# Expert slots of 128 tokens: one up product of 256 columns for the high and low rows, summed by VectorE, and gathers moved ahead of scatters

## The chip, the core and the metric

The kernel runs on one core of a Trainium2 chip. Its time is the device time of one execution in microseconds (us), and a version is judged by the median of several runs. TensorE multiplies matrices into PSUM, VectorE and ScalarE work on SBUF and PSUM, GpSimd (called POOL in the profile) works on SBUF and issues the indirect DMAs, and SyncE (SP) issues the plain DMAs. Each engine takes its own instructions in the order of the program; semaphores order the engines among each other.

## What is computed

The reference is one transformer layer on 2 sequences of 2048 tokens with 256 features: a modulated layer norm, attention of 16 heads, a second modulated layer norm, and a feed-forward layer of 8 experts, of which each token takes one. Only the last part is touched:

```python
logits = einsum('bsd,de->bse', h, Wg) + bg
expert_idx = argmax(logits, axis=-1)
a = gelu(einsum('bsd,edh->bseh', h, W1) + b1, approximate=False)   # 256 -> 1024
y = einsum('bseh,ehd->bsed', a, W2) + b2                           # 1024 -> 256
x = x + gb * take_along_axis(y, expert_idx)                        # the token's own expert
```

## The kernel before, in words

The stages run one after the other: projections, attention, a mixing stage that chooses each token's expert and scatters its normalized row into a region of that expert, and `stage_experts`, the last. There the 4096 tokens are worked on in 23 slots. The 16 first (`WIDE`) have 256 tokens (`NB` = 2 tiles of 128), the 7 others, 16 to 22, have one tile of 128: `TILES` has the number of tiles of a slot, `FIRST` their sum before it.
All products of fp32 numbers are made of fp16 pairs: weights `w1p`, `w2p` and rows `hp`, `gp2` hold a high half (index 0) and a low half (index 1), and a product is high x high + high x low + low x high. In the up product (`up`, line 1830) a slot goes through 8 chunks of 128 hidden columns (`FC`), each with 2 halves of the depth (`KC`) and 3 such products; two chunks (`Q`) fill one PSUM bank, of which `ps_1` has 5 (`NB1`), and a slot 4 banks (`NQ`).

A slot `i` goes through the engines so:

- TensorE: `up(i)`, then the transposition of the next slot's rows (`turn_in(i + 1)`, line 1814), then the down product of the slot before (`down(i - 1)`, bias at line 1846, weights at 1853, 24 products of 256 columns for a tile). Before `up(i)` it waits for `x_lo`, the low half of the slot's rows.
- ScalarE, for each of the 4 banks: two Gelus of 128 columns each out of PSUM into `ge` (line 1885), then the high half of `gp2` from `ge` for both (line 1888). After the fourth, the high half of the next slot's rows (`high_in`, line 1873).
- VectorE: the four low halves of `gp2` (`low`, line 1910), then `turned_in(i + 1)` (the token numbers, line 1900, and the low half of the next slot's rows, line 1902, which releases `up(i + 1)`), `prepare(i)` (lines 1922 to 1932: the token index and the gate of each row), and `output(i - 1)`: for each tile the product with the gate (line 1942) and the sum with the gathered rows `xg` (line 1947), which waits for their gather.
- GpSimd: for each tile an indirect DMA with a small instruction `hold` (line 1766) in front. `gather(i)` (line 1773) fetches the tokens' rows into `xg`, after `prepare(i)`; `scatter(i - 1)` (line 1783) writes the output rows, after `output(i - 1)`. In the loop the scatter comes first. `prepare(i)` waits for the scatters of slot `i - 2`, whose index buffer it writes again.
- SyncE loads the rows and the bias of a slot two slots ahead (lines 1297 and 1305).

In the trace, `ps` is `ps_1`; `ge`, `xg` and the gate lie in a buffer that it calls `vall`, and `gp2` lies in one called `early`.

Of the kernel before, what the change touches and what calls it, by code (L numbers as in the profile page):

```python
# [9 lines left out]
ALU = mybir.AluOpType  # L10
ACT = mybir.ActivationFunctionType
AX = mybir.AxisListType

P = 128
B, S, D, H = 2, 2048, 256, 16
HD = D // H
KC = D // P
# [14 lines left out]
WIDE = NTOK // TS  # L32
# [1666 lines left out]
def stage_experts(nc, g):  # L1699
    with ExitStack() as ctx:  # L1700
# [28 lines left out]
            sem("y_done"), sem("y_copied"))  # L1729
        y_out = [sem(f"y_out{i}") for i in range(2)]  # L1730
        xg_in = [sem(f"xg_in{i}") for i in range(2)]
        steps, holds = sem("steps5"), sem("holds")
        numbered, prepared, y_ready, xg_set = sem("numbered5"), sem("prepared"), sem("y_ready5"), sem("xg_set")

# [8 lines left out]
        with nc.Block() as block:  # L1743
# [16 lines left out]
            @block.gpsimd  # L1760
            def _(gp):
                def hold(earlier):

                    if earlier:
                        gp.wait_ge(holds, earlier)
                    nc.gpsimd.tensor_tensor(held[:, 1:2], held[:, 0:1], held[:, 0:1], ALU.add).then_inc(holds, 1)  # L1766

                def gather(i):

                    gp.wait_ge(prepared, i + 1)  # L1770
                    for n in range(TILES[i]):
                        hold(2 * FIRST[i] + n)
                        nc.gpsimd.indirect_dma_start(
                            out=xg[:, i % 2, n, :], out_offset=None, in_=g.x1_rows,
                            in_offset=bass.IndirectOffsetOnAxis(ap=index[:, i % 2, n:n + 1], axis=0),
                            bounds_check=last, oob_is_err=False).then_inc(xg_in[i % 2], 16)

                def scatter(i):

                    for n in range(TILES[i]):  # L1780
                        gp.wait_ge(y_ready, FIRST[i] + n + 1)
                        hold(2 * FIRST[i] + TILES[i] + n)
                        nc.gpsimd.indirect_dma_start(
                            out=g.out.rearrange("b s d -> (b s) d"),
                            out_offset=bass.IndirectOffsetOnAxis(ap=index[:, i % 2, n:n + 1], axis=0),
                            in_=ys[:, i % 2, n, :], in_offset=None,
                            bounds_check=last, oob_is_err=False).then_inc(y_out[i % 2], 16)

                last = gp.to_reg(NTOK - 1)
                nc.gpsimd.memset(b2s[:], 0.0).then_inc(zeroed, 1)  # L1790
                nc.gpsimd.memset(one3[:], 0.0).then_inc(ones_set, 1)
                gp.wait_ge(ones_set, 1)
                nc.gpsimd.memset(one3[0:3], 1.0).then_inc(ones_set, 1)
                nc.gpsimd.memset(xg, 0.0).then_inc(xg_set, 1)
                nc.gpsimd.memset(held[:], 0.0).then_inc(xg_set, 1)
                gp.wait_ge(xg_set, 2)
                for i in range(SLOTS):
                    if i:
                        scatter(i - 1)
                    gather(i)  # L1800
                scatter(SLOTS - 1)
                for u in range(2):
                    gp.wait_ge(y_out[u], 16 * sum(TILES[u::2]))

            @block.tensor
            def _(pe):
                def turn_in(i):

                    pe.wait_ge(h_in[i % 2], (i // 2 + 1) * 32)
                    if i:  # L1810
                        pe.wait_ge(x_lo, i)
                    for n in range(TILES[i]):
                        for k in range(KC):
                            mm = nc.tensor.transpose(ps_x[:, k, n * P:(n + 1) * P],  # L1814
                                                     ht[:, i % 2, n, k * P:(k + 1) * P], g.const[:, C_ID:C_ID + P])
                    mm.then_inc(x_turned, 1)

                def up(i):
                    e = pe.value_load(g.expert[i:i + 1, 0:1], min_val=0, max_val=E - 1)
                    pe.wait_ge(x_lo, i + 1)  # L1820
                    for f in range(FC):
                        bank = i * NQ + f // Q
                        if i == 0 and f == FC // 2:
                            turn_in(1)
                        if f % Q == 0 and bank >= NB1:
                            pe.wait_ge(g_done, (bank - NB1 + 1) * Q)
                        cols = slice(f * P, (f + 1) * P)
                        for k in range(KC):
                            for w, h in ((0, 0), (0, 1), (1, 0)):
                                mm = nc.tensor.matmul(ps_1[:, bank % NB1, f % Q, 0:TILES[i] * P],  # L1830
                                                      g.w1p[:, bass.ds(e, 1), w, k, cols].rearrange("p a n -> p (a n)"),
                                                      hp[:, i % 2, h, k, 0:TILES[i] * P], start=(k == 0 and w == 0 and h == 0),
                                                      stop=(k == KC - 1 and w == 1))
                        if f % Q == Q - 1:
                            mm.then_inc(f_done, 1)

                def down(i):

                    e = pe.value_load(g.expert[i:i + 1, 0:1], min_val=0, max_val=E - 1)
                    if i == 0:  # L1840
                        pe.wait_ge(b2_set, 1)
                        pe.wait_ge(g.w2_in, 16 * E)
                    for n in range(TILES[i]):
                        if i:
                            pe.wait_ge(y_copied, FIRST[i - 1] + n + 1)
                        nc.tensor.matmul(ps_y[:, n, 0:D], one3[:],  # L1846
                                         b2s[:, bass.ds(e, 1), :].rearrange("s a n -> s (a n)"),
                                         start=True, stop=False)
                        for f in range(FC):
                            if n == 0 and f % Q == 0:  # L1850
                                pe.wait_ge(g_lo, i * NQ + f // Q + 1)
                            for h, w in ((0, 0), (0, 1), (1, 0)):
                                mm = nc.tensor.matmul(ps_y[:, n, 0:D], gp2[:, i % 2, h, f, n * P:(n + 1) * P],  # L1853
                                                      g.w2p[:, bass.ds(e, 1), w, f, :].rearrange("p a n -> p (a n)"),
                                                      start=False, stop=(f == FC - 1 and h == 1))
                        mm.then_inc(y_done, 1)

                turn_in(0)
                pe.wait_ge(ones_set, 2)
                for i in range(SLOTS):  # L1860
                    up(i)
                    if 0 < i < SLOTS - 1:
                        turn_in(i + 1)
                    if i:
                        down(i - 1)
                down(SLOTS - 1)

            @block.scalar
            def _(act):
# [7 lines left out]
                for i in range(SLOTS):  # L1877
                    w = TILES[i] * P
                    for q in range(NQ):
                        if i:  # L1880
                            act.wait_ge(g_lo, (i - 1) * NQ + q + 1)
                        bank = i * NQ + q
                        act.wait_ge(f_done, bank + 1)
                        for f in range(q * Q, (q + 1) * Q):
                            nc.scalar.activation(ge[:, f, 0:w], ps_1[:, bank % NB1, f % Q, 0:w], ACT.Gelu, bias=b1c[:, i % 2, f:f + 1],  # L1885
                                                 scale=scale_of(S_UP)).then_inc(g_done, 1)
                        act.wait_ge(g_done, i * FC + (q + 1) * Q)
                        nc.scalar.activation(gp2[:, i % 2, 0, q * Q:(q + 1) * Q, 0:w], ge[:, q * Q:(q + 1) * Q, 0:w], ACT.Copy,  # L1888
                                             scale=scale_of(S_G)).then_inc(g_hi, 1)
                        if i == 0 and q == NQ // 2 - 1:  # L1890
                            high_in(1)
# [4 lines left out]
            def _(v):  # L1896
                def turned_in(i):
# [3 lines left out]
                    v.wait_ge(x_hi, i + 1)  # L1901
                    nc.vector.scalar_tensor_tensor(hp[:, u, 1, :, 0:w], ps_x[:, :, 0:w], scale_of(S_H), hp[:, u, 0, :, 0:w],  # L1902
                                                   ALU.mult, ALU.subtract).then_inc(x_lo, 1)

                def low(i, first=0, end=NQ):
                    w = TILES[i] * P
# [48 lines left out]
                for i in range(SLOTS):  # L1955
# [2 lines left out]
                        turned_in(1)  # L1958
                        low(0, NQ // 2)
                    else:  # L1960
                        low(i)
                        if i + 1 < SLOTS:
                            turned_in(i + 1)
                    prepare(i)
# [112 lines left out]
```

## Time and profile before

| | us |
|---|---|
| median of 3 runs | 1229.38 |
| lowest and highest | 1227.11, 1234.81 |
| the profiled execution | 1226.51 |
| its span, first to last instruction | 1224.8 |

The profile is of one execution. What lies around its span is 1.7 us. Times in the rows further on count from the start of the span. In it the expert stage starts at about 975 us and slot 16, the first of 128 tokens, at 1153.5 us; after the last scatter is issued, at 1216.8 us, some 8 us follow in which its transfer ends and the engines close the program.

### The profile page before, as it was taken

Reading aid. Unit: us, or ns where it says so; the run is one execution under the profiler, and the core shown is the slowest. Engines: PE = TensorE matmul, PEld = TensorE weight load, DVE = VectorE, ACT = ScalarE, POOL = GpSimd, SP = SyncE. Lnnn points to the kernel's source line nnn. Section 1 sums busy time; section 2 is a strip of 40 time slices with the busy share of each in tenths; the row PEclk is TensorE's granted clock in tenths of the full one; section 3 lists DMA queues with packets and bytes.
Section 4 is the critical chain, followed back from the end, with each engine's and each line's share of the span. In section 5 each row is a group of like instructions: output and inputs, shape, how many; then the busy total and the mean of one; then the engine's idle time right before and its main releaser. Section 6 shows DMA issues by size and latency. Waiting matters only on the chain. (4 is left out here: it accounts for less than half of the span.)

```text
span 1224.8 us, 26376 instructions
## 1 busy us (share of the span) xinstructions
PE 1116.2 (91%) x9355; PEld 550.8 (45%) x9355; DVE 942.1 (77%) x1571; ACT 873.4 (71%) x1774; POOL 524.3 (43%) x860
## 2 busy tenths in 40 slices
PE   7889679899999999999999999999899399999995
PEld 4545222232333333333333333232277289989874
DVE  5656899898898999999999999994088465666553
ACT  3675247688788888888888888888766177666663
POOL 3000125555556656655746731021038625544532
PEclk9999789899999999999999999999999599999998
DMA  9898131261552382471472442214067342222210
GB/s 305 270 362 172 52 56 51 93 146 60 157 116 95 110 181 76 143 172 53 156 170 72 126 89 63 77 37 115 22 206 261 135 145 69 70 70 73 63 42 2
DMA packets 107872, 144.86 MB, mean 118 GB/s; under 512 B 13205, under 2 KB 91417, under 8 KB 106526
## 3 DMA queue, kind: packets, MB, share of 16 engines
q1 hardware_dynamic: 102322, 130.56, 38.2%
q0 software_dynamic: 5280, 12.61, 3.1%
q8 instruction: 79, 1.29, 0.5%
q14 instruction: 47, 0.39, 0.1%
q10 hardware_dynamic: 144, 0.00, 0.0%
HBM read 78.15 MB, written 66.57 MB: 118 GB/s over the span
## 5 line engine op out<-in xcount | busy, mean ns | idle before, releaser
L1185 DVE TENSOR_REDUCE part<-ps_s 128x2 f32<-128x1024 f32 (+2 forms) x576 | 636.3, 1157 | 52.8 <-PE ps_s L1050 33.7
L1147 ACT ACTIVATE pr<-ps_w 128x512 f32<-128x512 f32 (+2 forms) x1152 | 579.0, 579 | 125.0 <-PE ps_w L1075 118.0
L1075 PE MATMUL ps_w<-qh,kh 53*128 53x512 f16 (+3 forms) x1280 | 331.6, 354 | 14.0 <-DMA qh<-mrow 5.4
L1095 PE MATMUL ps_o<-pr,vall 128*32 128x512 f32 (+3 forms) x2560 | 303.1, 547 | 0.3
L1050 PE MATMUL ps_s<-kh,qh 51*128 51x512 f16 (+3 forms) x1280 | 265.9, 359 | 29.8 <-DVE part L1185 23.5
L1075 PEld LDWEIGHTS ps_w<-qh,kh 53*128 53x128 f16 x1280 | 96.6, 94 | 268.0 <-ACT pr L1147 221.9
L1229 POOL TENSOR_SCALAR_AFFINE_SELECT pr<-pr 128x512 f32<-128x512 f32 x128 | 80.0, 635 | 189.7 <-ACT pr L1147 189.2
L1267 POOL TENSOR_SCALAR mod<-mod,ffn 128x256 f32<-128x256 f32 x128 | 118.1, 922 | 98.7 <-ACT pr L1147 97.1
L1885 ACT ACTIVATE vall<-ps,b1c,ffn 128x256 f32<-128x256 f32 (+1 forms) x184 | 86.5, 519 | 76.8 <-PE ps L1830 76.8
L1910 DVE SCALAR_TENSOR_TENSOR early<-vall,ffn,early 128x512 f16<-128x512 f32 (+1 forms) x92 | 62.5, 680 | 86.8 <-ACT early L1888 86.7
L1050 PEld LDWEIGHTS ps_s<-kh,qh 51*128 51x128 f16 x1280 | 65.8, 94 | 129.4 <-DVE part L1185 94.6
L1830 PE MATMUL ps<-hp,w1p 128*128 128x256 f16 (+1 forms) x1104 | 116.0, 259 | 2.9 <-DVE hp L1902 2.5
L1853 PE MATMUL ps_y<-w2p,early 128*128 x936 | 107.9, 273 | 0.0
L1830 PEld LDWEIGHTS ps<-hp,w1p 128*128 x1104 | 98.3, 98 | 18.9 <-issue 5.2
L1853 PEld LDWEIGHTS ps_y<-w2p,early 128*128 128x128 f16 x936 | 90.6, 98 | 11.1
L1095 PEld LDWEIGHTS ps_o<-pr,vall 128*32 128x32 f32 x2560 | 51.1, 108 | 84.7 <-issue 61.9
L1058 PE MATMUL ps_s<-mask_h,half_b 64*128 64x64 bf16 (+1 forms) x1024 | 70.8, 206 | 0.0
L1766 POOL TENSOR_TENSOR held<-held 128x1 f32<-128x1 f32 x78 | 16.4, 210 | 125.7 <-DVE ys L1947 111.4
L1058 PEld LDWEIGHTS ps_s<-mask_h,half_b 64*128 64x128 bf16 x1024 | 55.7, 96 | 17.6 <-issue 0.9
L1888 ACT ACTIVATE early<-vall,ffn 128x512 f16<-128x512 f32 (+1 forms) x92 | 60.4, 657 | 3.0
L883 PE MATMUL ps_q<-early,wqkv 128*128 128x512 f32 x128 | 57.0, 597 | 4.9 <-ACT early L749 4.9
L722 DVE SCALAR_TENSOR_TENSOR parts<-ps_q,scale,parts 128x512 f16<-128x512 f32 x32 | 23.5, 749 | 30.0 <-ACT parts L793 29.7
(233 smaller groups left out, 1106.3 us busy)
## 6 DMA issues: line engine op xcount, KB each, us to landing
sorted_h<-filler SPq DMA_DIRECT2D x34, 1028.0 KB, 6.0
w1p<-in_w_dram SPq DMA_DIRECT2D x8, 1024.0 KB, 8.8
w1p<-in_w SPq DMA_DIRECT2D x8, 1024.0 KB, 9.6
qk_rows<-parts SPq DMA_DIRECT2D x64, 128.0 KB, 4.8
mod<-in_w_dram SPq DMA_DIRECT2D x16, 512.0 KB, 5.0
mod<-in_w SPq DMA_DIRECT2D x16, 512.0 KB, 3.5
w_rows<-parts SPq DMA_DIRECT2D x16, 512.0 KB, 4.3
w2p<-w_rows SPq DMA_DIRECT2D x8, 1024.0 KB
```

The source lines that it names most:

```text
L1050: mm = nc.tensor.matmul(ps_s[:, buf, j // 2, at:at + n], qh[r % 2][row:row + R_MAX, j % 2, q0:q0 + P], kh[r % 2][row:row + R_MAX, j % 2, i ...
L1058: mm = nc.tensor.matmul(ps_s[:, buf, j // 2, at:at + P - first], g.half_b[row:row + 64, half, :], g.mask_h[row:row + 64, half * P:half * P ...
L1075: mm = nc.tensor.matmul(ps_w[:, bank, n * w:(n + 1) * w], kh[r % 2][row:row + R_ALL, j % 2, kb * P:(kb + 1) * P], qh[r % 2][row:row + R_AL ...
L1095: mm = nc.tensor.matmul(ps_o[HW * j:HW * (j + 1), col:CH], vall[b][:, kb, at:at + HW], pr[:, (r * NS + s) % NPR, j, col:CH], start=(kb == ...
L1147: nc.scalar.activation(pr[:, gs % NPR, j:j + h, col:CH], ps_w[:, n % NW, 0:h * w].rearrange("p (h q) -> p h q", h=h), ACT.Exp, scale=exp_s ...
L1185: nc.vector.tensor_reduce(into, ps_s[:, at % 2, :, 0:h * n].rearrange("p b (h k) -> p b h k", h=h), AX.X, ALU.max).then_inc(s_read, 1)
L1229: nc.gpsimd.affine_select(block_, block_, [[0, G], [1, P]], ALU.is_ge, 0.0, base=0, channel_multiplier=-1).then_inc(masked, 1)
L1267: nc.gpsimd.tensor_scalar(piece, piece, scale, None, ALU.mult).then_inc(split, 1)
L1830: mm = nc.tensor.matmul(ps_1[:, bank % NB1, f % Q, 0:TILES[i] * P], g.w1p[:, bass.ds(e, 1), w, k, cols].rearrange("p a n -> p (a n)"), hp[ ...
L1853: mm = nc.tensor.matmul(ps_y[:, n, 0:D], gp2[:, i % 2, h, f, n * P:(n + 1) * P], g.w2p[:, bass.ds(e, 1), w, f, :].rearrange("p a n -> p (a ...
L1885: nc.scalar.activation(ge[:, f, 0:w], ps_1[:, bank % NB1, f % Q, 0:w], ACT.Gelu, bias=b1c[:, i % 2, f:f + 1], scale=scale_of(S_UP)).then_i ...
L1910: nc.vector.scalar_tensor_tensor(gp2[:, i % 2, 1, at, 0:w], ge[:, at, 0:w], scale_of(S_G), gp2[:, i % 2, 0, at, 0:w], ALU.mult, ALU.subtra ...
```

## The change

In the slots of 128 tokens, the high weights are multiplied with the high and the low rows in one product of 256 columns, whose two halves stand side by side in the PSUM bank; the low weights are multiplied with the high rows into the first half, as before. A chunk takes 4 products where it took 6. VectorE adds the two halves of each bank (`whole_sum`, a reduction over the two) into a new SBUF tile `pre`, and ScalarE's Gelu reads `pre` in place of PSUM; it waits for the new semaphore `summed`. TensorE waits for the sum, where it waited for the Gelu, before it writes a bank again. On VectorE the sum of bank `q` stands ahead of the low half of bank `q - 1`, the first sum directly behind `output` of the slot before.

In all slots, GpSimd issues `gather(i)` ahead of `scatter(i - 1)`; the counts in `hold` follow the new order.

```diff
@@ -1729,6 +1729,7 @@
             sem("y_done"), sem("y_copied"))
         y_out = [sem(f"y_out{i}") for i in range(2)]
         xg_in = [sem(f"xg_in{i}") for i in range(2)]
+        pre, summed = sb("pre", [P, NQ, Q, P]), sem("summed")
         steps, holds = sem("steps5"), sem("holds")
         numbered, prepared, y_ready, xg_set = sem("numbered5"), sem("prepared"), sem("y_ready5"), sem("xg_set")
 
@@ -1769,7 +1770,7 @@
 
                     gp.wait_ge(prepared, i + 1)
                     for n in range(TILES[i]):
-                        hold(2 * FIRST[i] + n)
+                        hold(FIRST[i] + (FIRST[i - 1] if i else 0) + n)
                         nc.gpsimd.indirect_dma_start(
                             out=xg[:, i % 2, n, :], out_offset=None, in_=g.x1_rows,
                             in_offset=bass.IndirectOffsetOnAxis(ap=index[:, i % 2, n:n + 1], axis=0),
@@ -1779,7 +1780,7 @@
 
                     for n in range(TILES[i]):
                         gp.wait_ge(y_ready, FIRST[i] + n + 1)
-                        hold(2 * FIRST[i] + TILES[i] + n)
+                        hold(FIRST[i] + FIRST[min(i + 1, SLOTS - 1)] + TILES[min(i + 1, SLOTS - 1)] + n)
                         nc.gpsimd.indirect_dma_start(
                             out=g.out.rearrange("b s d -> (b s) d"),
                             out_offset=bass.IndirectOffsetOnAxis(ap=index[:, i % 2, n:n + 1], axis=0),
@@ -1795,9 +1796,9 @@
                 nc.gpsimd.memset(held[:], 0.0).then_inc(xg_set, 1)
                 gp.wait_ge(xg_set, 2)
                 for i in range(SLOTS):
+                    gather(i)
                     if i:
                         scatter(i - 1)
-                    gather(i)
                 scatter(SLOTS - 1)
                 for u in range(2):
                     gp.wait_ge(y_out[u], 16 * sum(TILES[u::2]))
@@ -1822,9 +1823,24 @@
                         bank = i * NQ + f // Q
                         if i == 0 and f == FC // 2:
                             turn_in(1)
-                        if f % Q == 0 and bank >= NB1:
+                        if f % Q == 0 and NB1 <= bank < NB1 + WIDE * NQ:
                             pe.wait_ge(g_done, (bank - NB1 + 1) * Q)
+                        elif f % Q == 0 and bank >= NB1:
+                            pe.wait_ge(summed, bank - NB1 - WIDE * NQ + 1)
                         cols = slice(f * P, (f + 1) * P)
+                        if TILES[i] == 1:
+                            for k in range(KC):
+                                nc.tensor.matmul(ps_1[:, bank % NB1, f % Q, :].rearrange("p (h t) -> p h t", h=2),
+                                                 g.w1p[:, bass.ds(e, 1), 0, k, cols].rearrange("p a n -> p (a n)"),
+                                                 hp[:, i % 2, :, k, 0:P], start=(k == 0), stop=False,
+                                                 skip_group_check=True)
+                                mm = nc.tensor.matmul(ps_1[:, bank % NB1, f % Q, 0:P],
+                                                      g.w1p[:, bass.ds(e, 1), 1, k, cols].rearrange("p a n -> p (a n)"),
+                                                      hp[:, i % 2, 0, k, 0:P], start=False, stop=(k == KC - 1),
+                                                      skip_group_check=True)
+                            if f % Q == Q - 1:
+                                mm.then_inc(f_done, 1)
+                            continue
                         for k in range(KC):
                             for w, h in ((0, 0), (0, 1), (1, 0)):
                                 mm = nc.tensor.matmul(ps_1[:, bank % NB1, f % Q, 0:TILES[i] * P],
@@ -1881,8 +1897,11 @@
                             act.wait_ge(g_lo, (i - 1) * NQ + q + 1)
                         bank = i * NQ + q
                         act.wait_ge(f_done, bank + 1)
+                        if TILES[i] == 1:
+                            act.wait_ge(summed, bank - WIDE * NQ + 1)
                         for f in range(q * Q, (q + 1) * Q):
-                            nc.scalar.activation(ge[:, f, 0:w], ps_1[:, bank % NB1, f % Q, 0:w], ACT.Gelu, bias=b1c[:, i % 2, f:f + 1],
+                            before = ps_1[:, bank % NB1, f % Q, 0:w] if TILES[i] > 1 else pre[:, q, f % Q, :]
+                            nc.scalar.activation(ge[:, f, 0:w], before, ACT.Gelu, bias=b1c[:, i % 2, f:f + 1],
                                                  scale=scale_of(S_UP)).then_inc(g_done, 1)
                         act.wait_ge(g_done, i * FC + (q + 1) * Q)
                         nc.scalar.activation(gp2[:, i % 2, 0, q * Q:(q + 1) * Q, 0:w], ge[:, q * Q:(q + 1) * Q, 0:w], ACT.Copy,
@@ -1901,6 +1920,15 @@
                     v.wait_ge(x_hi, i + 1)
                     nc.vector.scalar_tensor_tensor(hp[:, u, 1, :, 0:w], ps_x[:, :, 0:w], scale_of(S_H), hp[:, u, 0, :, 0:w],
                                                    ALU.mult, ALU.subtract).then_inc(x_lo, 1)
+
+                def whole_sum(i, q):
+
+                    bank = i * NQ + q
+                    v.wait_ge(f_done, bank + 1)
+                    if i > WIDE:
+                        v.wait_ge(g_done, ((i - 1) * NQ + q + 1) * Q)
+                    nc.vector.tensor_reduce(pre[:, q, :, :], ps_1[:, bank % NB1, :, :].rearrange("p f (h t) -> p f t h", h=2),
+                                            AX.X, ALU.add).then_inc(summed, 1)
 
                 def low(i, first=0, end=NQ):
                     w = TILES[i] * P
@@ -1958,7 +1986,14 @@
                         turned_in(1)
                         low(0, NQ // 2)
                     else:
-                        low(i)
+                        if TILES[i] == 1:
+                            whole_sum(i, 0)
+                            for q in range(1, NQ):
+                                whole_sum(i, q)
+                                low(i, q - 1, q)
+                            low(i, NQ - 1)
+                        else:
+                            low(i)
                         if i + 1 < SLOTS:
                             turned_in(i + 1)
                     prepare(i)
```

## Rows read from the trace of the kernel before

**Rows 1.** The page's first line.

```profile
span 1224.8 us, 26376 instructions
```

**Rows 2.** Two stretches: length, engines' busy time and instructions, granted clock, DMA share, GB/s.

```profile
990.00:1148.00 158.00, 157.68 (x1443) 141.40 (x1441) 100.03 (x242) 102.72 (x187) 73.88 (x114) 1.00 0.24 70
1170.00:1202.00 32.00, 30.21 (x300) 23.48 (x300) 17.07 (x55) 21.12 (x52) 10.21 (x16) 1.00 0.11 28
```

**Rows 3.** The chain that ended last, 1193 to 1203 us: start, us, what.

```profile
1194.11 4.21 PE ps L1830 x48
...
1202.08 1.03 PE ps L1830 x10
```

**Rows 4.** Line 1830 in slot 16, then slot 21: duration min/median/max ns, first and last start.

```profile
L1830 PE MATMUL ps<-hp,w1p x48: 219/219/228, 1153.5 to 1156.5; 128*128 128x128 f16 x48
L1830 PEldq FUSED_REGOPS  x25: 46/46/46, 1153.3 to 1156.4; - x25
...
L1830 PEldq FUSED_REGOPS  x32: 46/46/46, 1194.0 to 1198.0; - x32
```

**Rows 5.** Timeline of slot 21, ScalarE and VectorE: start, us, engine, line, operation.

```profile
1195.35 0.80 ACT L1885 ACTIVATE vall<-ps,b1c,ffn 128x128 f32<-128x128 f32 x2 [2.69 <-PE ps L1830]
...
1196.19 0.51 ACT L1888 ACTIVATE early<-vall,ffn 128x256 f16<-128x256 f32 x1
...
1196.73 0.48 DVE L1910 SCALAR_TENSOR_TENSOR early<-vall,ffn,early 128x256 f16<-128x256 f32 x1 [1.57 <-ACT early L1888]
...
1199.07 0.79 ACT L1885 ACTIVATE vall<-ps,b1c,ffn 128x128 f32<-128x128 f32 x2
...
1200.90 0.47 DVE L1902 SCALAR_TENSOR_TENSOR hp<-ps_x,ffn,hp 128x256 f16<-128x256 f32 x1
...
1202.38 0.42 DVE L1942 TENSOR_TENSOR ys<-ps_y,vall 128x256 f32<-128x256 f32 x1
1202.83 0.42 DVE L1947 TENSOR_TENSOR ys<-ys,vall 128x256 f32<-128x256 f32 x1
```

**Rows 6.** Groups by line and shape: busy us, mean ns of one, idle before.

```profile
L1185 DVE TENSOR_REDUCE part<-ps_s 128x2 f32<-128x768 f32 x64 | 60.3, 951 | 3.5 <-PE ps_s L1058 2.3
...
L1185 DVE TENSOR_REDUCE part<-ps_s 128x4 f32<-128x512 f32 x32 | 21.9, 685 | 5.0 <-PE ps_s L1058 4.2
...
L1888 ACT ACTIVATE early<-vall,ffn 128x256 f16<-128x256 f32 x28 | 14.2, 508 | 0.9
...
L1873 ACT ACTIVATE hp<-ps_x,ffn 128x256 f16<-128x256 f32 x7 | 3.2, 454 | 0.0
```

**Rows 7.** Timeline of slots 16 and 17: ScalarE, then VectorE, then TensorE.

```profile
1154.41 0.81 ACT L1885 ACTIVATE vall<-ps,b1c,ffn 128x128 f32<-128x128 f32 x2 [3.16 <-PE ps L1830]
...
1163.81 0.81 ACT L1885 ACTIVATE vall<-ps,b1c,ffn 128x128 f32<-128x128 f32 x2 [4.00 <-PE ps L1830]
...
1155.07 0.42 DVE L1947 TENSOR_TENSOR ys<-ys,vall 128x256 f32<-128x256 f32 x1
...
1163.65 0.42 DVE L1947 TENSOR_TENSOR ys<-ys,vall 128x256 f32<-128x256 f32 x1 [1.80 <-DMA vall<-x_rows,index]
1163.99 0.42 DVE L1942 TENSOR_TENSOR ys<-ps_y,vall 128x256 f32<-128x256 f32 x1
...
1162.88 3.21 PE L1830 MATMUL ps<-hp,w1p 128*128 128x128 f16 x48
```

**Rows 8.** Timeline of slot 22 and the end; last, DMA issues by line, us to landing.

```profile
1203.33 0.81 ACT L1885 ACTIVATE vall<-ps,b1c,ffn 128x128 f32<-128x128 f32 x2 [2.57 <-PE ps L1830]
...
1212.71 1.04 POOL L1773 DMA_INDIRECT vall<-x_rows,index  x1 [0.16 <-POOL held L1766]
...
1213.59 0.42 DVE L1942 TENSOR_TENSOR ys<-ps_y,vall 128x256 f32<-128x256 f32 x1 [2.72 <-PE ps_y L1853]
1214.94 0.42 DVE L1947 TENSOR_TENSOR ys<-ys,vall 128x256 f32<-128x256 f32 x1 [0.92 <-DMA vall<-x_rows,index]
...
vall<-x_rows,index POOLq DMA_INDIRECT x13, 2.8
```

## The prediction, made before the changed kernel was built

> **What bounds the kernel now.** I first asked where the change acts. Its product and its sums concern only the seven slots of 128 tokens, the last 60 us or so of a span of 1224.8 us [rows 1]; the 16 slots of 256 tokens keep their instructions, apart from the order of two Pool calls. The table by stage [rows 2] shows the wide stretch with TensorE busy 157.7 of 158 us at the full granted clock (1.00, so 2.4 GHz). Nothing there is changed on TensorE, so I leave that stretch at zero. The narrow stretch has TensorE at 30.2 of 32 us, ScalarE at 21.1 and VectorE at 17.1: nothing but TensorE looks full.
>
> The chain of waits [rows 3] follows TensorE from slot to slot: the up product of slot 21 starts at 1194.11 and that of slot 22 at 1202.08, a period of 7.97 us. So TensorE sets it, but its array does not. The view of the up line [rows 4] shows the same 48 products in two slots. In slot 16 they start from 1153.5 to 1156.5, 0.064 us apart, because their instructions had queued up behind the wide slot. In slot 21 they take 4.21 us, 0.088 us each [rows 3]. What keeps its pace in both is the address step of the sequencer: 32 steps in slot 21, 4.0 us over 31 gaps or 0.129 us each, and in slot 16, beside the faster products, 25 steps in 3.1 us, again 0.129. There are four in a 128-column chunk of the hidden layer, one for each new weight address (high or low weights, two halves of the depth), whether one product or two follow it.
>
> Now the order in time of slot 21 on the other engines [rows 5]. ScalarE starts its first Gelu at 1195.35, 1.24 us after the product, and the fourth pair at 1199.07: 1.24 us a pair. VectorE's last step towards the next slot's product ends at 1201.37, 0.7 us before that product. Behind it VectorE computes the gate and then the output (its two instructions at 1202.38 and 1202.83). Now that tail costs nothing: the first low half of a slot, at 1196.73, comes after 1.57 us of idle VectorE, waiting for ScalarE.
>
> **The change part by part.**
>
> *The product.* In each narrow slot 48 weight-and-product pairs become 32, half of them of 256 columns. The columns are the same (16x256 + 16x128 = 48x128). The weight addresses are the same four in a chunk, so I expect the same 32 address steps and the same 4.1 us: saving 0. The other end is that each removed pair is worth its 4.21/48 = 0.088 us [rows 3], 1.4 us a slot. I take 0, because the two halves of rows 4 have one step pace at two product paces. The Trainium skill ("TensorE: Matmul & The Clock Gate", Back-to-back issue gap) gives about 81 ns for a sustained pair of 128 columns, which would make the 16 pairs worth 1.3 us a slot; the 0.064 us of slot 16 and the step pace speak against it here.
>
> *The sums.* Four a slot are put on VectorE, each over a bank of 512 numbers in PSUM. The nearest row is the reduction of the attention stage over the same 512 numbers, 0.685 us [rows 6]; it writes 4 results and reads in order, the new one writes 256 and reads two strided halves. Lower end 0.62 (that row less the overlap with the next instruction), upper end twice the row, 1.37. I take 0.685: the same op, source and size.
>
> *Gelu from SBUF.* ScalarE now reads a tile in SBUF. Two rows of one shape and output differ in the source alone, 508 ns from SBUF and 454 ns from PSUM [rows 6]: 0.054 us more. It counts once for each pair of Gelus, since the conversion behind them waits for the last: 0.22 us a slot, between 0 and 0.22.
>
> *Where the first sum stands.* VectorE takes its work in order, and the first sum of a slot stands behind the gate and the output of the slot before. Behind it on VectorE stand the other sums and all low halves; ScalarE waits for it, and TensorE's next product waits for the end of ScalarE's four pairs and of VectorE's conversion. That closes a ring, all in rows 5: from first Gelu to the second output step 7.48 us (1195.35 to 1202.83); 0.34 until VectorE can take the next instruction (1163.65 to 1163.99, rows 7); 0.685 for the sum; 0.05 for the hand-over, an estimate by the 0.03 us between the end of the first conversion (1196.19 + 0.51) and its low half (1196.73); and 0.22 for the Gelus: **8.78 us** instead of 7.97. The product itself is no part of it: the bank is ready 1.24 us after its start, and the product starts some 2.4 us before that Gelu. The second sum starts when the second bank is there and ends before its Gelu. The third and fourth follow the low halves of the first and second pair: low half 1.38 us after its Gelu, 0.40 until the next, 0.735, which is 2.52 against the 2.48 us at which ScalarE would come; that costs a few hundredths. Bounds of the ring: 8.5 (0.62, no dearer Gelu) and, with 1.37, about 10.5, as each longer sum then also delays the third and fourth pairs.
>
> *The first narrow slots* [rows 7]. Slot 16: VectorE is through the output of slot 14 at 1155.07 + 0.34 = 1155.41, the sum and hand-over end at 1156.15, so Gelu starts there instead of at 1154.41. TensorE isn't held: it has two wide down products until 1162.88. The output of slot 15 then comes at 1156.15 + 0.22 + 7.03 = 1163.40, has two tiles (0.45 + 0.34 + 0.45 + 0.34) and lets VectorE go at 1164.98; the Gelu of slot 17 starts at 1165.72 instead of 1163.81, **+1.9 us**. The wait of 1.80 us for a gathered tile [rows 7] goes, since that gather now comes earlier, but it lies on the part of VectorE that slot 17 waits for only through this sum; it is counted here. From slot 17 to 22 five rings of 8.78 give 1165.72 + 43.9 = 1209.6 instead of 1203.33 [rows 8]: **+6.3 us**. Slot 22's own Gelus add 0.22.
>
> *Pool's order.* In each slot the gather is moved ahead of the scatter of the slot before. It waits for the prepared index, which VectorE has before that output, so it holds nothing up; its issues, 1.04 us each and two in a wide slot, put the scatter back by some 2.5 us. Its buffer is asked for again a slot (11 us wide) later; cost 0, and if that cover were gone, what is left of these 2.5 us. At the end the last output waits for its gather until 1214.94 [rows 8], though its first step started at 1213.59 and takes 0.45: **-0.9 us**. The gather lands 2.8 us after its issue [rows 8], and now starts with the last index, over 3 us before that step.
>
> Sum: +6.3 + 0.2 - 0.9 = **+5.6 us**. The profiled execution took 1226.5 us, so it would be 1232.1; the median of the three runs lies 2.9 above it, and with it I give 1235.
>
> **The rivals.** *The sums are hidden.* If ScalarE and VectorE keep their slack, the period stays with the address steps at 7.97 and only the end gains: -0.9 us, with a little lost in slot 17, so 1229. For it: VectorE has 15 us of idle in the 32 us of rows 2. Against it: that idle lies between ScalarE's pairs, not between the output and the first sum. *Fewer pairs count.* If address steps go with pairs, the array gains 1.4 us a slot, and if besides the sums were hidden, ScalarE's chain would set the period: 7.26 from product to conversion, less 0.35 for the earlier bank (four pairs of 0.088), with the hand-over 6.96. Five periods are then 5.0 us shorter, with the end 5.9: 1223. It needs two things that the rows speak against. *Slower: the strided read.* If the sum takes 1.37 us because of its two halves or its 256 results, the ring is about 10.5 us, 2.5 over the present period: 5 x 2.5, some 3 at the entry, less 0.9, so +15: 1244. It becomes slower by over 1% from a sum of about 1.15 us on. For it: no row has such a read; against it: on 768 numbers the reduction takes 0.951 us [rows 6], 1.04 ns for each number more, so little of it is anything but reading. *It doesn't do what it says:* the weight loads fall for certain; a gain from that is the second rival.
>
> **How the numbers follow.** Forecast 0.69, sums hidden 0.20, fewer pairs 0.04, strided read 0.07. The range 1228 to 1241 holds the forecast with a ring of 8.5 to 9.2 (five periods, so 4 to 8 us), the first rival at 1229, and the 4 us by which a median of such runs (1227.1 to 1234.8) may lie off; it leaves out the two small rivals. About 1%, 12 us, is what a measurement of this kernel can tell from no change. No case but the strided read reaches it: faster 0.02, same 0.89, slower 0.09.
>
> **What the profile will show.** Products from slot to slot 8.5 to 9 us apart, each released by VectorE's conversion and no longer by issue; 32 address steps in a narrow slot and 32 loads; sums near 0.69 us; Gelus of 128 columns near 0.50 us; first sums directly behind output steps; no wait for the last gather. A period of 8 us or below with the first sum idle in front of it would refute the ring. The granted clock should stay at 1.00: TensorE now idles up to 1 us in a slot, and already idled 1.8 of the 32 us of rows 2 at 1.00; a drop to 1.2 GHz would make the forecast too low.

## The result and the profile after

The changed kernel takes 1236.89 us (median of 11 runs, 1235.17 to 1240.24), the kernel before, run beside it, 1228.53 us. The ratio is 1.0058, 95% interval 1.0042 to 1.0075, so 5 to 9 us slower: a small, clear loss, less than the 1% bound. The forecast was 5.6 us more, 1235 us.

The profiled execution has 172 instructions fewer and 11 us more:

```profile
span 1235.8 us, 26204 instructions
```

The same narrow stretch in the table by stage [rows 2]: TensorE fell from 30.2 to 25.9 us, VectorE rose from 17.1 to 23.5, ScalarE stayed. No engine is full any more, as a ring of waits would leave it. The granted clock of the stretch is 0.95 where it was 1.00:

```profile
1170.00:1202.00 32.00, 25.93 (x202) 19.84 (x202) 23.50 (x62) 21.16 (x50) 8.98 (x13) 0.95 0.11 31
```

The clock fell in one place, behind the longest idle time of TensorE in the narrow slots, in the product of slot 18 (timeline, then table by stage):

```profile
1175.17 0.28 PE L1833 MATMUL ps<-hp,w1p 128*128 128x256 f16 x1 [2.21 <-DVE hp L1921]
...
1176.50:1179.50 3.00, 3.00 (x20) 2.43 (x20) 2.12 (x5) 1.84 (x5) 2.53 (x3) 0.50 0.07 12
```

A granted clock of 0.50 is the lower of TensorE's two levels, 1.2 GHz. It isn't what made the slots longer: from the first Gelu of slot 18 to that of slot 19 it is 8.96 us, as in the slots at 1.00 (8.95 to 9.00), and in a run further on (the sums alone) the same stretch stays at 1.00 and the slots at 8.96.

The chain of waits shows what did. Where it followed TensorE from product to product [rows 3], it now has no product in it. It is a ring, a chain of waits that leads back to its own start in the next slot; this is one turn, from sum to sum (start, us, what):

```profile
1194.76 0.69 DVE pre L1930
...
1195.56 0.89 ACT vall L1904 x2
...
1196.88 0.87 ACT vall L1904 x2
...
1198.21 0.89 ACT vall L1904 x2
...
1199.53 0.87 ACT vall L1904 x2
...
1200.97 0.42 DVE early L1938
...
1201.52 0.39 DVE hp L1921
...
1202.13 0.36 DVE gate L1955
...
1202.92 0.43 DVE ys L1970
...
1203.71 0.69 DVE pre L1930
```

First sum, four pairs of Gelus, the next slot's rows, the gate, the output, the next first sum: 8.95 us from 1194.76 to 1203.71. TensorE waits for VectorE's conversion instead of its own address steps, as its timeline says (start, us, engine, line, operation, idle before and what ended it):

```profile
1193.09 0.28 PE L1833 MATMUL ps<-hp,w1p 128*128 128x256 f16 x1 [1.15 <-DVE hp L1921]
...
1202.05 0.28 PE L1833 MATMUL ps<-hp,w1p 128*128 128x256 f16 x1 [1.07 <-DVE hp L1921]
```

The address steps are all still there. The view of the two lines of the new product over 1201 to 1211 us, one slot and the first step of the next, counts 17 and 16 of them:

```profile
L1833 PEldq FUSED_REGOPS  x17: 46/46/46, 1201.9 to 1210.9; - x17
...
L1837 PEldq FUSED_REGOPS  x16: 46/46/46, 1202.1 to 1206.1; - x16
```

The new sum and the Gelu that reads it, by line and shape; they answer to the 685 ns reduction of [rows 6] and to the 445 ns that a Gelu of this size took out of PSUM, the first line here, of before:

```profile
L1885 ACT ACTIVATE vall<-ps,b1c,ffn 128x128 f32<-128x128 f32 x56 | 22.2, 445 | 19.6 <-PE ps L1830 19.6
...
L1904 ACT ACTIVATE vall<-pre,b1c,ffn 128x128 f32<-128x128 f32 x56 | 24.4, 482 | 25.4 <-DVE pre L1930 22.2 <-PE ps L1837 3.2
...
L1930 DVE TENSOR_REDUCE pre<-ps 128x256 f32<-128x512 f32 x28 | 18.7, 684 | 0.1
```

The first narrow slots, which answer to [rows 7], in the timeline. The wait of 1.80 us for the gather is gone, and a new one of 0.22 us for a scatter has come in the preparation of slot 16 (in the wide slots there are such waits too, of up to 0.84 us):

```profile
1155.84 0.27 PE L1833 MATMUL ps<-hp,w1p 128*128 128x256 f16 x1
...
1158.59 0.88 ACT L1904 ACTIVATE vall<-pre,b1c,ffn 128x128 f32<-128x128 f32 x2 [4.97 <-DVE pre L1930]
...
1165.17 0.15 DVE L1950 TENSOR_SCALAR batch<-number 128x1 f32<-128x1 f32 x1 [0.22 <-DMA out<-ys,index]
...
1168.67 0.88 ACT L1904 ACTIVATE vall<-pre,b1c,ffn 128x128 f32<-128x128 f32 x2 [4.33 <-DVE pre L1930]
```

And the end, which answers to [rows 8], with a stretch of the table by stage:

```profile
1213.51 0.88 ACT L1904 ACTIVATE vall<-pre,b1c,ffn 128x128 f32<-128x128 f32 x2 [3.21 <-DVE pre L1930]
...
1220.98 0.39 PE L1862 MATMUL ps_y<-b2s,one 128*128 x1 [2.26 <-DVE ys L1970]
1221.16 4.29 PE L1869 MATMUL ps_y<-w2p,early 128*128 x24
...
1226.02 0.43 DVE L1975 TENSOR_TENSOR ys<-ys,vall 128x256 f32<-128x256 f32 x1
...
1221.00:1225.00 4.00, 4.00 (x23) 3.03 (x24) 0.30 (x1) 0.00 (x0) 2.44 (x3) 0.59 0.02 0
```

The last output step no longer waits for its gather. But TensorE had idled 2.26 us before the last down product, and that product ran for 4.29 us at a mean granted clock of about 0.6, where 2.81 us was its length at 1.00.

Counted from the start of slot 16's product, the difference between the two profiles is this:

| stretch | before | after | difference | forecast |
|---|---|---|---|---|
| product to first Gelu, slot 16 | 0.93 | 2.75 | +1.8 | +1.7 |
| first Gelu of slot 16 to that of 17 | 9.40 | 10.08 | +0.7 | +0.2 |
| first Gelu of slot 17 to that of 22 | 39.52 | 44.84 | +5.3 | +4.4 |
| first Gelu of slot 22 to the last output step | 11.61 | 12.51 | +0.9 | -0.7 |
| sum | 61.46 | 70.18 | +8.7 | +5.6 |

The rest of the 11 us, 2.4, lies ahead of slot 16. It is not laid to the change: the slots of 256 tokens stay 11.13 us apart, and in the twelve profiles of this study slot 16 starts anywhere from 1153.1 to 1158.9 us, with either order of Pool's calls (1153.1 to 1157.4 with the old one, 1153.7 to 1158.9 with the new). So single profiles are compared from slot 16 on.

### The profile page after: what moved, and what is told of

It reads as the page before. It is cut to its first block and busy times, and to the rows that moved or that the text cites. A ratio compares the mean times of both kernels' runs of the same rounds, so it can differ in the third digit from the quotient of the medians.

```text
span 1235.8 us, 26204 instructions
## 1 busy us (share of the span) xinstructions
PE 1122.0 (91%) x9243; PEld 551.9 (45%) x9243; DVE 960.1 (78%) x1599; ACT 876.2 (71%) x1774; POOL 532.6 (43%) x860
## 5 line engine op out<-in xcount | busy, mean ns | idle before, releaser
L1904 ACT ACTIVATE vall<-ps,b1c,ffn 128x256 f32<-128x256 f32 x128 | 64.5, 553 | 57.9 <-PE ps L1846 57.9
L1846 PE MATMUL ps<-hp,w1p 128*128 128x256 f16 x768 | 89.1, 277 | 1.7 <-DVE hp L1921 1.6
L1846 PEld LDWEIGHTS ps<-hp,w1p 128*128 x768 | 76.1, 99 | 12.3 <-issue 2.4
L1767 POOL TENSOR_TENSOR held<-held 128x1 f32<-128x1 f32 x78 | 21.2, 272 | 128.6 <-DVE vall L1960 124.3
L1774 POOL DMA_INDIRECT vall<-x_rows,index x39 | 46.5, 1192 | 5.9 <-POOL held L1767 3.4
```

Source lines behind the costliest of these rows:

```text
L1904: nc.scalar.activation(ge[:, f, 0:w], before, ACT.Gelu, bias=b1c[:, i % 2, f:f + 1], scale=scale_of(S_UP)).then_inc(g_done, 1)
```

## The experiments

The theory: address steps, not pairs, paced TensorE, so the wider product gains nothing; the first sum of a slot closes a ring through VectorE and ScalarE that takes 8.97 us. The rivals: pairs are worth their time; VectorE or ScalarE simply has too much work; Pool's order is to blame. The lower clock in one slot is a further one, answered above. Periods below are between the first Gelus of consecutive slots. Runs with one time only are read by their profile.

**The product alone.** Without the sums, and with the scatter first, as before; Gelu reads the first half of the bank.

```diff
-    whole_sum(i, 0)
-    for q in range(1, NQ):
-        whole_sum(i, q)
-        low(i, q - 1, q)
-    low(i, NQ - 1)
+    low(i)
...
-    before = ps_1[:, bank % NB1, f % Q, 0:w] if TILES[i] > 1 else pre[:, q, f % Q, :]
+    before = ps_1[:, bank % NB1, f % Q, 0:w]
```

> Pool's old order and the product of 256 columns, but no sums: Gelu reads the first half of the bank out of PSUM, as before, so the part of the low rows with the high weights is left out of the result. Theory (32 address steps a slot set TensorE's pace): products of the narrow slots stay 7.9 to 8.1 us apart although 16 of 48 pairs are gone. Rival (each pair is worth 0.088 us): 1.4 us less on TensorE, and ScalarE's chain then sets about 7.0 us, 5 us less in all.

Timeline of ScalarE, the first Gelus of slots 20 and 21:

```profile
1186.91 0.81 ACT L1900 ACTIVATE vall<-ps,b1c,ffn 128x128 f32<-128x128 f32 x2 [2.61 <-PE ps L1835]
...
1194.78 0.81 ACT L1900 ACTIVATE vall<-ps,b1c,ffn 128x128 f32<-128x128 f32 x2 [2.46 <-PE ps L1835]
```

7.87 us here, 7.89 on average of five against 7.90 before (7.42 to 8.12 slot by slot), with 16 of 48 pairs gone. The product is worth nothing by itself; the rival of 7.0 us falls. The number of columns is the same in both kernels, and it doesn't set the pace either: the same 48 products took 3.21 us in slot 17 [rows 7] and 4.21 in slot 21 [rows 3].

**One load of the expert's number.** This takes away sequencer work and no product, from the kernel before.

```diff
 def up(i):
-    e = pe.value_load(g.expert[i:i + 1, 0:1], min_val=0, max_val=E - 1)
+    e = numbers[i] = pe.value_load(g.expert[i:i + 1, 0:1], min_val=0, max_val=E - 1)
 def down(i):
-    e = pe.value_load(g.expert[i:i + 1, 0:1], min_val=0, max_val=E - 1)
+    e = numbers[i]
```

> The kernel before with the expert's number loaded into TensorE's register once a slot, for the up and the down product, instead of twice. Theory (TensorE's sequencer set the narrow slots of before): some 0.7 us of its steps go in each, and ScalarE's chain then sets about 7.4 us instead of 7.9 to 8.1: 2 to 3 us less in all. Rival (the array or the banks set them): 7.9 stays.

```profile
1181.57 0.81 ACT L1887 ACTIVATE vall<-ps,b1c,ffn 128x128 f32<-128x128 f32 x2 [1.98 <-PE ps L1832]
...
1189.02 0.81 ACT L1887 ACTIVATE vall<-ps,b1c,ffn 128x128 f32<-128x128 f32 x2 [2.04 <-PE ps L1832]
```

That is 7.45 us, and 7.42 on average: all 48 pairs are there and the slots are half a microsecond shorter. Together the two runs show that the sequencer paced TensorE. What is gone is, for one, TensorE's idle time of 0.36 us ahead of most down products; the up products keep their 32 address steps. That these steps set the pace inside an up product rests on rows 4 and on the run before, since no run took one away. In time it is less clear: the profile from slot 16 on is 3 us shorter, the ratio is 0.9994 (0.9981 to 1.0006), so between 2.3 us less and 0.7 more. What gives back the difference isn't known.

**Pool's order alone**, in the kernel before.

```diff
 for i in range(SLOTS):
+    gather(i)
     if i:
         scatter(i - 1)
-    gather(i)
```

> The kernel before with Pool's order alone changed: each gather ahead of the scatter of the slot before. Theory (the sums make the whole loss, Pool's order only helps at the end): slots of 256 tokens stay at 11.13 us, slots of 128 at 7.9 to 8.1 us, and the last output step loses its wait of 0.92 us for the gather, so 0.9 us less than before. Rival (the scatter that comes later holds the index buffer, as the 0.22 us wait of VectorE in slot 17 of the changed kernel suggests): the narrow slots get longer by 0.2 us or more each, 1 to 3 us more than before in all.

The ratio is 0.9996 (0.9985 to 1.0008), so between 1.8 us less and 1.0 more: the 0.9 us less that was expected is inside, and no change is too. The profile decides for the end: the last output step comes 1.0 us earlier after slot 22's first Gelu (10.65 us, 11.61 before). The narrow slots keep 7.93 us. The list of waits from 1153 to 1226 us (in all, times, longest) has VectorE's preparation waiting for scatters, a line that the list of before doesn't have:

```profile
DVE batch L1922 <- DMA out<-ys,index: 4.8, 3, 2.6
```

Here these waits lie beside other work, since the slots don't get longer. So Pool's order is not free; it makes VectorE wait for scatters, and costs what VectorE can't spare.

**The sums alone**: the changed kernel with the scatter first again, the reverse of the diff above.

> The changed kernel with Pool's old order (scatter first), so the product of 256 columns and the sums alone. Theory (VectorE's ring of output, first sum, Gelus and next rows): first Gelus of the narrow slots stay 8.97 us apart; between slots 16 and 17 the 0.22 us wait for the scatter goes. The last gather now lands at about the time of the last output step, since that one comes late already. Rival (Pool's order makes part of the longer slots): 8.7 us or less apart.

```profile
1187.84 0.88 ACT L1904 ACTIVATE vall<-pre,b1c,ffn 128x128 f32<-128x128 f32 x2 [3.21 <-DVE pre L1930]
...
1196.80 0.88 ACT L1904 ACTIVATE vall<-pre,b1c,ffn 128x128 f32<-128x128 f32 x2 [3.21 <-DVE pre L1930]
```

8.96 us: the whole ring is the sums'. From slot 16 to 17 it is 9.75 instead of 10.08, so Pool's order cost 0.3 us there, by these two profiles. The end did not go as expected, and tells something else:

```profile
1222.23 0.28 PE L1862 MATMUL ps_y<-b2s,one 128*128 x1 [2.24 <-DVE ys L1970]
1222.35 2.81 PE L1869 MATMUL ps_y<-w2p,early 128*128 x24
...
1226.62 0.43 DVE L1975 TENSOR_TENSOR ys<-ys,vall 128x256 f32<-128x256 f32 x1 [0.93 <-DMA vall<-x_rows,index]
```

After the same idle time TensorE kept its full clock here, so the old wait of 0.93 us for the gather was back. In the changed kernel's profile the slower clock took 1.5 us and the earlier gather gave 0.9.

**The first sum twice, the second sum twice.** The same additional reduction, into a spare tile, ahead of the first sum of each slot or of the second. This is the first; the other has `q == 1`.

```diff
 def whole_sum(i, q):
...
+    if q == 0:
+        if i > WIDE:
+            v.wait_ge(again, i - WIDE)
+        nc.vector.tensor_reduce(spare[:], ps_1[:, bank % NB1, :, :].rearrange("p f (h t) -> p f t h", h=2),
+                                AX.X, ALU.add).then_inc(again, 1)
     nc.vector.tensor_reduce(pre[:, q, :, :], ...
```

> The changed kernel with one more reduction of the same size, into a spare tile, ahead of the first sum of each slot. Theory (the first sum lies in the ring): the first Gelus of the narrow slots move from 8.97 to 9.57 us apart, 0.6 for each slot and some 4 us in all. Rival (sums lie beside other work): 8.97 stays.

> The changed kernel with the same additional reduction ahead of the second sum of each slot, so the same work for VectorE. Theory (place in the ring, not amount): the second sum then ends 1.97 us after the first one starts and its Gelu comes at 2.1, so 8.97 to 9.05 stays. Rival (VectorE's amount of work sets the period): 9.57, as with the first sum doubled.

First Gelus of two slots, with the first sum twice:

```profile
1191.68 0.88 ACT L1905 ACTIVATE vall<-pre,b1c,ffn 128x128 f32<-128x128 f32 x2 [3.81 <-DVE pre L1936]
...
1201.23 0.88 ACT L1905 ACTIVATE vall<-pre,b1c,ffn 128x128 f32<-128x128 f32 x2 [3.81 <-DVE pre L1936]
```

and with the second sum twice:

```profile
1193.51 0.88 ACT L1905 ACTIVATE vall<-pre,b1c,ffn 128x128 f32<-128x128 f32 x2 [3.21 <-DVE pre L1936]
1202.46 0.88 ACT L1905 ACTIVATE vall<-pre,b1c,ffn 128x128 f32<-128x128 f32 x2 [3.21 <-DVE pre L1936]
```

9.55 and 8.95 us. The same work costs 0.6 us a slot in one place and nothing in the other. VectorE's amount of work is out as a cause; place is what counts.

**The first sum ahead of the output.**

```diff
     prepare(i)
+    if WIDE <= i < SLOTS - 1:
+        whole_sum(i + 1, 0)
     if i:
         output(i - 1)
```

> The changed kernel with the first sum of the next slot moved ahead of the output step of the slot before, behind the gate. Theory (ring): the output leaves the ring, and what is left is rows of the next slot at 6.35 us after the first Gelu, 0.14 to the product, 1.24 to the bank, 0.80 for the sum and the hand-over: 8.53 us instead of 8.97. Rival (VectorE's or ScalarE's amount of work, or Gelu's reading from SBUF, sets the period, not the order): 8.97 stays. Either way more than the 7.97 of before.

```profile
1185.63 0.88 ACT L1904 ACTIVATE vall<-pre,b1c,ffn 128x128 f32<-128x128 f32 x2 [2.70 <-DVE pre L1930]
1194.21 0.88 ACT L1904 ACTIVATE vall<-pre,b1c,ffn 128x128 f32<-128x128 f32 x2 [2.75 <-DVE pre L1930]
```

8.58 us, 8.52 to 8.60 in the later slots. The sum now waits for TensorE's bank (0.24 us at 1193.40), as the theory has it.

**Gelu from PSUM**, still behind the sum; TensorE again waits for the Gelu before it writes a bank. The part of the low rows with the high weights is left out of the result.

```diff
-    if f % Q == 0 and NB1 <= bank < NB1 + WIDE * NQ:
+    if f % Q == 0 and bank >= NB1:
         pe.wait_ge(g_done, (bank - NB1 + 1) * Q)
-    elif f % Q == 0 and bank >= NB1:
-        pe.wait_ge(summed, bank - NB1 - WIDE * NQ + 1)
...
-    before = ps_1[:, bank % NB1, f % Q, 0:w] if TILES[i] > 1 else pre[:, q, f % Q, :]
+    before = ps_1[:, bank % NB1, f % Q, 0:w]
```

> The changed kernel with Gelu reading the first half of the bank in PSUM, still waiting for the sum, so that the part of the low rows with the high weights is left out of the result. Theory (reading from SBUF costs 0.08 us for each pair of Gelus, four pairs in the ring): 8.64 to 8.7 us a slot. Rival (the source costs nothing in the ring): 8.97.

```profile
1186.45 0.81 ACT L1902 ACTIVATE vall<-ps,b1c,ffn 128x128 f32<-128x128 f32 x2 [3.21 <-DVE pre L1928]
1195.19 0.81 ACT L1902 ACTIVATE vall<-ps,b1c,ffn 128x128 f32<-128x128 f32 x2 [3.21 <-DVE pre L1928]
```

8.74 us, 0.23 less than 8.97: the source counts, but for less than the four pairs' 0.33, and the slots are longer than the 8.64 to 8.7 that was expected. The faster Gelus of the third pair come upon the third sum, which follows the first low half on VectorE: that pair starts 1.33 us after the second, where the others are 1.25 apart.

**The ring opened further**: the first sum ahead of the output, and the next slot's rows converted ahead of the fourth pair (ScalarE, `high_in`) and its low half (VectorE, `turned_in`).

```diff
+    if TILES[i] == 1 and q == NQ - 2 and i < SLOTS - 1:
+        high_in(i + 1)
...
+    turned_in(i + 1)
     low(i, NQ - 1)
```

> The changed kernel with the first sum ahead of the output step, as in the run before, and in the narrow slots the next slot's rows converted ahead of the fourth pair of Gelus and its low half instead of behind them. Theory (order, not work): ScalarE's chain of 8.53 us loses 1.3, so TensorE's address steps set the period again, 7.9 to 8.1 us. Rival (ScalarE and VectorE have too much work with the sums): 8.4 us or more stays.

VectorE's conversion, then TensorE's product, then the first Gelus of two slots:

```profile
1189.79 0.47 DVE L1923 SCALAR_TENSOR_TENSOR hp<-ps_x,ffn,hp 128x256 f16<-128x256 f32 x1
...
1190.41 0.28 PE L1833 MATMUL ps<-hp,w1p 128*128 128x256 f16 x1 [0.31 <-DVE hp L1923]
...
1185.17 0.88 ACT L1904 ACTIVATE vall<-pre,b1c,ffn 128x128 f32<-128x128 f32 x2 [2.33 <-DVE pre L1932]
...
1193.29 0.88 ACT L1904 ACTIVATE vall<-pre,b1c,ffn 128x128 f32<-128x128 f32 x2 [2.33 <-DVE pre L1932]
```

8.12 us. Order alone took 0.85 of the 8.97, with the same work on ScalarE and VectorE, so ScalarE's amount of work is out as well. But the step that I named did not come last: the product is still released by the conversion, 0.31 us after TensorE was free, and the first sum stands behind the gate. A shorter ring of the same kind sets it, not the address steps. With the sums this is the best of these runs and still above the 7.90 of before.

**A lean version without the sums**: the kernel before with gathers first, one load of the expert's number and the rows converted ahead of the fourth pair (the three diffs together).

> The kernel before, without sums, with Pool's gathers ahead of its scatters, one load of the expert's number, and in the narrow slots the next slot's rows converted ahead of the fourth pair. Theory: ScalarE's chain gives way too, TensorE's sequencer sets 7.1 to 7.3 us a narrow slot, and the end loses its wait of 0.9 us: 4 to 5 us less than before in all. Rival (one of the chains is bound elsewhere): 1 to 3 us less.

```profile
1184.73 0.81 ACT L1887 ACTIVATE vall<-ps,b1c,ffn 128x128 f32<-128x128 f32 x2 [1.84 <-PE ps L1832]
1191.95 0.81 ACT L1887 ACTIVATE vall<-ps,b1c,ffn 128x128 f32<-128x128 f32 x2 [1.81 <-PE ps L1832]
```

7.22 us, 7.10 on average, and 1223.47 us against 1229.9 beside it: ratio 0.9954 (0.9938 to 0.9969), 4 to 8 us faster than before. It beats both kernels, by shortening the two chains that the profile of before shows and adding no work. How much of it each of the three parts gives isn't shown: the third was not run without the others.

## Why the prediction was right

The forecast of +5.6 us lies at the low end of the 5 to 9 us. Its terms went as follows; those that were off were all on the low side.

*The product at nothing*: right, by the product alone (7.89 against 7.90) and by the load (shorter slots with every pair in place). The Trainium skill's 81 ns for a sustained pair of 128 columns ("TensorE: Matmul & The Clock Gate", Back-to-back issue gap) would, as an estimate, have given 1.3 us a slot. This case's trace doesn't agree: pairs came 64 ns apart in slot 16 and 88 ns apart in slot 21 [rows 3, 4], and 16 pairs less were worth nothing.

*The sum at 0.685*: 0.684 measured. Neither the two halves nor the 256 results cost anything, so the slower rival had no ground.

*The ring at 8.78*: right in mechanism (one sum twice, the other twice, the sum moved), 0.19 short in size. Gelus came 1.32 us a pair and not 1.29, that is 0.08 dearer than before and not 0.054: some 0.1 us in four pairs. The hand-over from sum to Gelu took 0.12 us (1194.76 + 0.68 to 1195.56) and not 0.05. Five rings made 0.9 us of it.

*The first narrow slots at +1.9*: 2.5. Here "Pool's order at cost 0" was mis-sized: the delayed scatter held VectorE for 0.22 us just where the ring begins, and without Pool's order 0.33 us of the difference is gone.

*The end at -0.9*: wrong in the profile, which has +0.9 where the forecast with the dearer Gelus has -0.7. The gather's wait went as forecast, but I gave TensorE's idle time before the last down product no price; at the lower clock it cost 1.5 us there. The remark on a drop of the clock named that risk and looked for it in the slots. There too the sign failed: TensorE idled not up to 1 us but 2.21 ahead of slot 18, and the clock was at 0.50 for some 3 us, though it cost nothing, as no product is in the ring. How often the clock falls at the end of the timed runs isn't known; so the profile's 8.7 us can't be set against the 5 to 9 us of the times term by term.

The rival that the sums are hidden fell to the chain of waits; that idle VectorE time is spread between ScalarE's pairs was the right objection.

## What to carry to other kernels

Fewer instructions help only where they pace the engine: count what the sequencer does for each, and look for a stretch where the same instructions run faster behind a queue. A new step on an engine with idle time cost nothing or nearly its full length here, depending on where in that engine's order it stood; follow the ring from its end back to its own start in the next turn, output steps included. An average of 50 or 70% busy says nothing on it. The slower clock of slot 18, on an engine outside the ring, cost nothing.

## What the runs showed of the hardware

Address steps with a register followed each other on TensorE's sequencer about 0.13 us apart [rows 4], and without the second load of the expert's number the slots were 0.48 us shorter (7.90 against 7.42). VectorE's reduction over the two halves of a PSUM bank, read in strides, with 256 results, took as long (684 ns) as a plain one with 4 (685 ns). After idle times of about 2 to 2.9 us before the last down product, its 24 products took 4.29 to 4.47 us at a mean granted clock of 0.62 to 0.64 in five profiles, and 2.81 us at 1.00 in two (idle 1.81 and 2.24 us), so idle times that look alike ended at either level. In slot 18 of three profiles, after idle times of 2.01 to 2.45 us, the clock was at 0.50 for some 3 us of the up product, and the slots were as long as the others of their run.
